# A graph network kernel on one core: layer 1's edges in one pass instead of two

## The edit

Layer 1's edges pass once, in 105 groups of 4 steps and 21 chunks of 5 groups. er is kept in float32 and brought by a float32 matmul of one float32 one-hot; el of the sources is added into the same PSUM bank by a matmul with the identity, in all steps, and no longer by VectorE. The gathered groups stay in an SBUF ring of 11 and are summed eight slots later, with a softmax by chunks as in layer 0 whose running sums are rescaled at chunk starts; the linear part of er is dropped, since it shifts all scores of a destination alike. The store of the groups and their read, the separate softmax and the separate aggregation go, and with them the key comparisons in `combine`. The 14 loads of the feed-forward's weights are issued in the feed-forward itself. The mixer's head statistics are taken partly while er is made and partly in the first slots, and its 25 tiles are mixed in slots 11 to 35. The loops are unrolled.

```diff
--- before.py
+++ after.py
@@ combine @@
-        keyS = ph.sb("key_scan", [GROUPS, 3, GROUP * P])
-            for o in range(3):
-                sp.dma_start(keyS[:, o, :], S.key_dram[o:o + STEPS * P].rearrange("(p e) -> p e", p=GROUPS)
-                             ).then_inc(ph["keys_in"], 16)
-            own = Own(dve, ph["dve_own"])
-            dve.wait_ge(ph["keys_in"], 48)
-            for n, o in ((0, 0), (1, 2)):
-                own(v.tensor_tensor(S.cut[:, n, :], keyS[:, 1, :], keyS[:, o, :], ALU.not_equal))
-            own.wait()
-            own(v.tensor_scalar(S.cut[:, :, :], S.cut[:, :, :], -BIG, None, ALU.mult))
-            own.wait()
-            for n in range(2):
-                own(v.tensor_reduce(S.row_cut[:, n:n + 1], S.cut[:, n, :], AX.X, ALU.min))
@@ gather_edges, onehot_T, softmax_weights, aggregate, score_and_mix_layer1: removed @@
@@ ffn_layer1 @@
+        @block.sync
+        def _(sp):
+            load(sp, ph)
+                if t == 0:
+                    pe.wait_ge(ph["weights_in"], 16 * S.ffn_loads)
+            act.wait_ge(ph["weights_in"], 16 * S.ffn_loads)
@@ new @@
+def score_mix_sum_layer1(nc, S, A):
+
+    LANES, CHUNK = 11, 5
+    GROUPS4 = STEPS // FOUR
+    STEPS_C = CHUNK * FOUR
+    CHUNKS = GROUPS4 // CHUNK
+    WEIGH, SUM = 7, 8
+    SLOTS1 = GROUPS4 + SUM
+    BLOCKS, MIX = 8, 11
+    THIRD_BANK = FOUR * (MIX + NODE_TILES + 2 - SUM)
...
+        er = ph.sb("er", [P, NODE_TILES, D])
+        got = ph.sb("el_of_sources", [P, LANES, FOUR, D + 1])
+        relB = ph.sb("rel_bcast", [P, 3, FOUR * P], BF16)
+        hot = ph.sb("dst_onehot_T", [P, 2, FOUR * P])
...
+        added_by_pe = lambda g, half: True
+        added_by_dve = lambda g, half: sum(not added_by_pe(k, m) for k in range(g + 1) for m in range(2)
+                                           if (k, m) <= (g, half))
+        z_bank = lambda g, half: g % 2 * 2 + half
+        z_of = lambda g, j: ps[:, z_bank(g, j // 2), j % 2 * D:(j % 2 + 1) * D]
+
+        def sums_bank(m):
+            return 4 + m % 2 if m < THIRD_BANK else 4 + (m - THIRD_BANK) % 3
+
+        def bank_used(m):
+            return max((n for n in range(max(0, m - 3), m) if sums_bank(n) == sums_bank(m)), default=None)
+
...
+        @block.gpsimd
+        def _(pool):
+            for g in range(GROUPS4):
+                if g >= LANES:
+                    pool.wait_ge(ph["sums_psum"], FOUR * (g - LANES + 1))
+                    pool.sem_inc(ph["gather_gate"], 1)
+                for j in range(FOUR):
+                    nc.gpsimd.indirect_dma_start(got[:, g % LANES, j, :], None, S.eltab_dram, bass.IndirectOffsetOnAxis(
+                        ap=S.srcX[:, g * FOUR + j:g * FOUR + j + 1], axis=0)).then_inc(ph[f"gathered{g % LANES}"], 16)
+
...
+            def magnitude(g, half):
+                if not group_ok(g):
+                    return
+                if added_by_pe(g, half):
+                    act.wait_ge(ph["z_psum"], 2 * g + half + 1)
+                else:
+                    act.wait_ge(ph["z_ready"], added_by_dve(g, half))
+                z = ps[:, z_bank(g, half), :]
+                a.activation(z, z, ACT.Abs).then_inc(ph["abs_ready"], 1)
+
+            def distances(g):
+                if not group_ok(g):
+                    return
+                if g:
+                    act.wait_ge(ph["hotw_ready"], g)
+                for j in range(FOUR):
+                    ins = a.activation(far[:, j, :], S.iota_row[:, :], ACT.Abs, scale=-1.0,
+                                       bias=S.relX[:, g * FOUR + j:g * FOUR + j + 1])
+                ins.then_inc(ph["distances"], 1)
+
+            def weigh(g):
+                if not group_ok(g):
+                    return
+                act.wait_ge(ph["distances"], g + 1)
+                act.wait_ge(ph["weights_ready"], g // CHUNK + 1)
+                if g >= 2:
+                    act.wait_ge(ph["sums_psum"], FOUR * (g - 1))
+                for j in range(FOUR):
+                    k = g % CHUNK * FOUR + j
+                    ins = a.activation(hotw[:, g % 2, j, :], far[:, j, :], ACT.Relu,
+                                       scale=minus[:, g // CHUNK % 2, k:k + 1],
+                                       bias=weight_ring[:, g // CHUNK % 2, k:k + 1])
+                ins.then_inc(ph["hotw_ready"], 1)
+
...
+            for s in range(SLOTS1):
+                if ends_chunk(s - 2):
+                    exps(s // CHUNK - 1)
+                magnitude(s, 0)
+                if s == WEIGH - 1:
+                    act.wait_ge(ph["prepared"], 1)
+                weigh(s - WEIGH)
+                magnitude(s, 1)
+                for piece in ACT_LATER.get(s, ()):
+                    heads(piece)
+                distances(s - WEIGH + 1)
+
...
+            def dots(g, half):
+                if not group_ok(g):
+                    return
+                dve.wait_ge(ph["abs_ready"], 2 * g + half + 1)
+                for j in range(2 * half, 2 * half + 2):
+                    k = g % CHUNK * FOUR + j
+                    ins = v.tensor_tensor_reduce(out=z_of(g, j), in0=z_of(g, j), in1=attn[:, :], scale=1.0, scalar=0.0,
+                                                 op0=ALU.mult, op1=ALU.add,
+                                                 accum_out=score_ring[:, g // CHUNK % 2, k:k + 1])
+                ins.then_inc(ph["dotted"], 1)
+
+            def scores(c):
+                x = score_ring[:, c % 2, :]
+                last = (c + 1) * CHUNK
+                dve.wait_ge(ph["dotted"], 2 * last)
+                for g in range(c * CHUNK, last):
+                    dve.wait_ge(ph[f"gathered{g % LANES}"], 16 * FOUR * (g // LANES + 1))
+                for g, h, n in parts(c):
+                    y = x[:, g % CHUNK * FOUR:(g % CHUNK + n) * FOUR].rearrange("p (g j) -> p g j", j=FOUR)
+                    own(v.tensor_tensor(y, y, got[:, h:h + n, :, D], ALU.add))
+                own.wait()
+                for g, h, n in parts(c):
+                    own(v.memset(got[:, h:h + n, :, D], 1.0))
+                v.tensor_tensor(x, x, S.penX[:, cols(c)], ALU.add).then_inc(ph["score_ready"], 1)
+
...
+            def chain(c):
+                R = STEPS_C
+                rc = row_cut[0:1, :, cols(c)]
+                dve.wait_ge(ph["score_psum"], c + 1)
+                if c:
+                    own(v.tensor_copy(carry[0:1, 0, 0:1], carry[0:1, 0, R:R + 1]))
+                own.wait()
+                own(v.tensor_tensor_scan(fwd[0:R, ::-1], cut[0:R, 0:P], score, -BIG, ALU.add, ALU.max))
+                own(v.tensor_tensor_scan(bwd[0:R, ::-1], cut[0:R, P:0:-1], score[:, ::-1], -BIG, ALU.add, ALU.max))
+                own.wait()
+                own(v.transpose(ends[:, 0, :], fwd[:, 0:32]))
+                own(v.transpose(ends[:, 1, :], bwd[:, 0:32]))
+                own.wait()
+                own(v.tensor_tensor_scan(carry[0:1, 0, 1:R + 1], rc[:, 0, :], ends[0:1, 0, 0:R], carry[0:1, 0, 0:1],
+                                         ALU.add, ALU.max))
+                own(v.tensor_tensor_scan(carry[0:1, 1, 0:R - 1][:, ::-1], rc[:, 1, R - 1:0:-1], ends[0:1, 1, R - 1:0:-1],
+                                         -BIG, ALU.add, ALU.max))
+                own.wait()
+                own(v.transpose(carryT[:, 0, :], carry[:, 0, :]))
+                own(v.transpose(carryT[:, 1, :], carry[:, 1, :]))
+
...
+            def add(g, j):
+                if not group_ok(g):
+                    return
+                if j == 0:
+                    blocks_of[g] = dst_blocks4(dve, S, g)
+                m = g * FOUR + j
+                sums = S.acc[:, bass.ds(blocks_of[g][j], 1), :]
+                dve.wait_ge(ph["sums_psum"], m + 1)
+                if m:
+                    dve.wait_ge(ph["added"], m)
+                new = ps[:, sums_bank(m):sums_bank(m) + 1, 0:D + 1]
+                if m % STEPS_C == 0:
+                    c = g // CHUNK
+                    dve.wait_ge(ph["weights_ready"], c + 1)
+                    ins = v.scalar_tensor_tensor(sums, sums, rescale[:, c % 2:c % 2 + 1], new, ALU.mult, ALU.add)
+                else:
+                    ins = v.tensor_tensor(sums, sums, new, ALU.add)
+                ins.then_inc(ph["added"], 1)
+
...
+            for t in range(NODE_TILES):
+                if t == 15:
+                    row_cuts()
+                er_row(t)
+                if t % 3 == 2:
+                    heads(EARLY[t // 3])
...
+            for s in range(SLOTS1):
+                add_rows(s, 0)
+                add(s - SUM, 0)
+                add_rows(s, 1)
+                add(s - SUM, 1)
+                dots(s, 0)
+                add(s - SUM, 2)
+                dots(s, 1)
+                if ends_chunk(s - 1):
+                    chain(s // CHUNK - 1)
+                add(s - SUM, 3)
+                onehot(s + 2)
+                if s % CHUNK == 3 and s < GROUPS4:
+                    cuts(s // CHUNK)
```

(125 more changed lines are left out.)

688 lines of the change are left out of this document (319 added, 369 removed).

## The computation

```python
def _L1_gnn_ref(feat, W_src, b_src, W_dst, b_dst, attn, src, dst):
    el = feat @ W_src + b_src
    er = feat @ W_dst + b_dst
    e = jax.nn.leaky_relu(el[src] + er[dst], 0.2)
    score = e @ attn
    smax = jax.ops.segment_max(score, dst, num_segments=N)
    ex = jnp.exp(score - smax[dst])
    ssum = jax.ops.segment_sum(ex, dst, num_segments=N)
    a = ex / ssum[dst]
    return jax.ops.segment_sum(el[src] * a[:, None], dst, num_segments=N)
```

## The kernel as it stood

| | |
|---|---|
| median of 3 runs | 2438.73 us (2437.36 to 2447.24) |
| the profiled execution's own time | 2443.55 us |
| its span | 2441.8 us |
| TensorE busy, matmul | 1840.3 us, 75% |
| VectorE busy | 1390.3 us, 57% |
| ScalarE busy | 1005.4 us, 41% |
| GpSimd busy | 1124.4 us, 46% |
| mean granted TensorE clock | 0.827 |

### One profiled run, no edit

The page is one execution under the profiler, slowest core; times in us unless marked ns, Lnnn a source line. Parts: engine busy times, 40 slices in busy tenths (PEclk is TensorE's granted clock), DMA queues, the critical chain, the costliest instruction groups (busy, mean ns, idle before and its releaser), DMA issues. The chain is left out here.

```text
span 2441.8 us, 41782 instructions
## 1 busy us (share of the span) xinstructions
PE 1840.3 (75%) x10078; PEld 1441.9 (59%) x10079; DVE 1390.3 (57%) x4647; ACT 1005.4 (41%) x2705; POOL 1124.4 (46%) x1583
## 2 busy tenths in 40 slices
PE   4888877787864999999755555555665389968996
PEld 3466656665543999999614444433444267757874
DVE  6568876677656111111145488777767677763433
ACT  2466567777621333333201222222222289945540
POOL 1757777666300111111180377777777468820000
PEclk7998888888875999999857787556777589989995
DMA  5635444444206555555331378888888489920001
GB/s 153 143 102 135 125 129 122 109 117 119 58 33 198 173 185 182 177 189 174 108 95 63 88 230 239 223 235 225 233 230 235 131 262 280 282 87 1 1 1 53
DMA packets 248808, 361.80 MB, mean 148 GB/s; under 512 B 36630, under 2 KB 203568, under 8 KB 248684
## 3 DMA queue, kind: packets, MB, share of 16 engines
q1 hardware_dynamic: 139000, 173.01, 23.1%
q0 software_dynamic: 45408, 124.48, 20.2%
q10 hardware_dynamic: 64276, 62.81, 7.5%
HBM read 284.30 MB, written 75.90 MB: 148 GB/s over the span
## 5 line engine op out<-in xcount | busy, mean ns | idle before, releaser
L2250 POOL DMA_INDIRECT re_mix_sum_xn_of_sources<-h_table,src_by_step x420 | 404.7, 964 | 229.9 <-issue 115.8
L507 POOL DMA_INDIRECT score_mix_el_of_sources<-el_table,score_mix_gather_idx x420 | 409.0, 974 | 117.6 <-issue 115.4
L1706 PE MATMUL ps<-er_parts,score_mix_dst_onehot_T 128*128 x1260 | 270.3, 371 | 169.6 <-DVE score_mix_dots L1618 151.5
L2769 PE MATMUL ps<-re_mix_sum_xn_of_sources,_mix_sum_weighted_onehot 128*128 128x257 f32 x840 | 295.5, 454 | 41.2 <-DVE edge_sums L2487 37.0
L1535 ACT ACTIVATE ps<-ps 128x1280 f32<-128x1280 f32 x84 | 102.6, 1222 | 415.7 <-DVE ps L1609 415.7
L1706 PEld LDWEIGHTS ps<-er_parts,score_mix_dst_onehot_T 128*128 128x128 bf16 x1260 | 132.2, 120 | 230.6 <-issue 187.4
L1163 ACT ACTIVATE experts_hidden_T<-ps,experts_g_b_b 128x128 f32<-128x128 f32 x448 | 127.9, 369 | 270.4 <-PE ps L1206 270.4
L2487 DVE TENSOR_TENSOR edge_sums<-edge_sums,ps 128x257 f32 x399 | 166.7, 418 | 125.6 <-PE ps L2769 94.5
L1206 PEld LDWEIGHTS ps<-experts_xe_T,experts_expert_w 128*128 128x128 f32 x1792 | 210.9, 194 | 5.3 <-ACT experts_hidden_T L1163 1.2
L1206 PE MATMUL ps<-experts_xe_T,experts_expert_w 128*128 128x128 f32 x1792 | 211.5, 277 | 1.8 <-DVE experts_xe_T L1132 1.8
L726 PE MATMUL ps<-aggregate_step_rows,ggregate_weighted_onehot 128*128 128x257 f32 x840 | 195.5, 391 | 17.1 <-DVEq L704 15.1
(11 more groups left out here) (468 smaller groups left out, 3420.5 us busy)
## 6 DMA issues: line engine op xcount, KB each, us to landing
experts_expert_w<-in_eW SPq DMA_DIRECT2D x56, 1024.0 KB, 5.0
rows_by_step<-score_mix_el_of_sources ACTq DMA_DIRECT2D x84, 640.0 KB, 4.4
aggregate_step_rows<-rows_by_step SPq DMA_DIRECT2D x84, 640.0 KB, 5.6
score_mix_sum_rel_bcast<-rel_by_step_rows SPq DMA_DIRECT2D x84, 160.0 KB, 3.3
score_mix_rel_bcast<-rel_by_step_rows SPq DMA_DIRECT2D x84, 160.0 KB, 4.4
expert_w<-in_eW SPq DMA_DIRECT2D x8, 1024.0 KB, 12.2
y_by_slot<-experts_y_rows ACTq DMA_DIRECT2D x56, 128.0 KB, 1.7
re_mix_sum_xn_of_sources<-h_table,src_by_step POOLq DMA_INDIRECT x420, 2.9
```

Of the source, the lines that this page charges most:

```text
L507: nc.gpsimd.indirect_dma_start(got[:, h, j, :], None, table, bass.IndirectOffsetOnAxis(ap=idx[:, h, j:j + 1], axis=0)).then_inc(ph[f"gathe ...
L1706: mm(z(half)[:, j * D:(j + 1) * D], hot_j, S.er3[:, bass.ds(b, 1), m, :].squeeze(1), start=m == 0, stop=m == 2)
L2250: nc.gpsimd.indirect_dma_start(got[:, g % LANES, j, :], None, S.htab_dram, bass.IndirectOffsetOnAxis(ap=S.srcX[:, g * GROUP + j:g * GROUP ...
L2769: mm(ps[:, sums_bank(m), 0:D + 1], hotw[:, g % 2, j, :], got[:, g % LANES, j, :], start=True, stop=True).then_inc(ph["sums_psum"], 1)
```

## On the chip

Run time went down by 2.6%.

| | before | after |
|---|---|---|
| median | 2439.14 us (2437.36 to 2447.24) | 2376.98 us (2372.61 to 2385.76) |
| ratio, 95% interval | | 0.9743 (0.9707 to 0.9780) |
| profiled execution, span | 2441.8 us | 2370.9 us |
| instructions | 41782 | 38264 |
| data moved by DMA | 361.80 MB | 251.62 MB |

What follows compares the result with a forecast made beforehand. TensorE, no longer the gathers, was to bound the edges: 751 us against 812, 61 less; combining 12 less, projection 3 less, feed-forward 7 more, so 2439 became 2370, then 2360 us with shorter steady slots; range 2300 to 2425.

Steps and rivals of the forecast that it cites:

- The gathers stop being the bound: Layer 1's edge slots: four gathers at 1.25 us each take 5.0 us a group and no longer bound; TensorE will.
- 24 float32 matmul instructions set the floor of a slot: Merged edge pass: six float32 matmul instructions a step at 0.233 us each at full clock, so TensorE needs 5.6 us a group.
- VectorE's bursts make one slot in five long: Merged edge pass: VectorE's work comes in bursts of one slot in five, and TensorE can run only about a slot ahead.
- 6.5 us a slot, 683 us in all: Merged edge pass of layer 1: 105 slots at 6.5 us, giving 683 us.
- VectorE, put at 4.9 us a slot: Merged edge pass: dots, sums, one-hot and a fifth of a chunk's softmax take VectorE 4.9 us a slot.
- a shorter steady part: Merged edge pass: slots a little shorter in the steady part, used to lower the forecast from 2370 to 2360 us.
- The unadjusted sum, 2370: Whole kernel: 2439 - 61 - 12 - 3 + 7 = 2370 us, before the allowance for shorter steady slots.
- The rival with TensorE's clock near 0.85: Edge stage: bursts leave the clock near 0.85, slot 7.3 us, stage 835 us, kernel 2450 us; no chance of its own given.
- The tail of eight slots: End of layer 1's edge stage: the last eight slots take 20 us.
- Dropping the keys from the combining: Combining the experts: 7.0 us of waiting for keys and some 5 of VectorE work go, 12 us less.
- The separate softmax: Layer 1's edges, between first and second pass: the global softmax takes about 45 us and is removed.
- Moving the weights' loads: Feed-forward: its weights are now loaded inside it, 7 us more.

## Review

### Why the prediction was right, and which of its terms were off

The prediction was 2360 us with a range of 2300 to 2425; the kernel takes 2377. A slot is one turn of the merged pass, in which each engine does its share of one group of four steps; the mixer's 25 tiles are mixed in slots 11 to 35.

**The main cause.** The kernel is 62 us faster by the medians (ratio 0.9743, 0.9707 to 0.9780), and 71 by the two profiled executions, because a second pass of 198 us and a softmax of 31 us were folded into a first pass in which TensorE had been idle 43% of the time. The first pass grew for it, from 533 us to 685, and a tail of 31 us was added, so the edge part of layer 1 went from 815 us to 764. That is 51 of the 71 us; most of the rest is work around it that the merged form no longer needs, 7 us at the start of the combining and 7 before the feed-forward. The 198 us could not vanish whole, since their 840 matmul instructions and those that add el are now TensorE's work in the slots.

**The gathers stop being the bound: right.** The prediction put four gathers at 5.0 us a slot. In after GpSimd waits 204 us for TensorE's sums, and slots take 6.5 us. The gathers are a near second, though: with el left out of the scores, 1.7 us less for TensorE a slot, the kernel was only 33 us faster (105 x 1.7 would be 179), and TensorE then waited 49.3 us in 400 us for gathers, against 15.5. It also waited 43.6 us for one-hots, against 15.6, and ran at clock 0.93 instead of 0.99.

**24 float32 matmul instructions set the floor of a slot: right, the price slightly high.** The prediction took 0.233 us for one, 5.6 us a slot. In the trace they follow one another every 0.215 us, and the quietest slots take 5.3 us. The Trainium skill, page FP8 and Floating Point Precision, section TensorE Precision Notes, says that true float32 makes four passes through the array. By an estimate from that page, four passes of 256 columns, at one column a period of 2.4 GHz, are 0.427 us. The trace agrees: a product of 256 columns is recorded as two instructions, 0.43 us in sum at a granted clock of 0.99.

**VectorE's bursts make one slot in five long: right, and shown.** Four added scans, 1.4 us of VectorE work a chunk and 29 us in all, cost 60 us in the chain's slot (2437 us) and 13 us in a quiet slot (2390 us, whose interval overlaps that of the kernel after). VectorE's total work is the same in both, so it does not set the pace; where the work stands does. That the cost is twice the work was not foreseen. TensorE waited more, 69.1 us before its er products instead of 46.3, and its granted clock fell from 0.99 to 0.94, by which the same 2520 matmul instructions were recorded with 803 us instead of 775. The way it reaches TensorE is seen in the trace of after. TensorE waits in one stretch of 400 us (us in total, times, longest):

```profile
PE ps L2912 <- DVE ore_mix_sum_dst_onehot_T L2685: 15.6, 11, 1.4
PE ps L2912 <- DMA re_mix_sum_el_of_sources<-el_table,src_by_step: 15.5, 19, 2.5
PE ps L2925 <- DVE _mix_sum_scores_of_chunk L2719: 5.7, 11, 0.7
PE ps L2896 <- DVE x L2677: 5.1, 5, 2.3
```

The first of these lines, in one place, on TensorE and then on VectorE:

```profile
start us, us, engine line op out<-in xcount [idle before <-releaser]
...
1883.42 0.59 PE L2946 MATMUL ps<-re_mix_sum_el_of_sources,ance_and_weighted_onehot 128*128 128x257 f32 x2
1885.43 0.69 PE L2912 MATMUL ps<-score_mix_sum_er,ore_mix_sum_dst_onehot_T 128*128 x2 [1.41 <-DVE ore_mix_sum_dst_onehot_T L2685]
```

```profile
1882.83 0.41 DVE L2738 TENSOR_TENSOR_SCAN core_mix_sum_max_forward<-score_mix_sum_cuts,ps 20x128 f32<-20x128 f32 x1
...
1884.42 0.16 DVE L2750 STREAM_TRANSPOSE score_mix_sum_carry_cols<-score_mix_sum_carry_rows 32x32 f32<-32x32 f32 x1
1884.51 0.38 DVE L2795 TENSOR_TENSOR xn_then_edge_sums<-xn_then_edge_sums,ps 128x257 f32 x1
1884.81 0.48 DVE L2685 TENSOR_SCALAR ore_mix_sum_dst_onehot_T<-score_mix_sum_rel_bcast,iota_col 128x512 f32<-128x512 bf16 x1
```

TensorE's last sum starts at 1883.42; the next er product waits for the one-hot, which VectorE makes only after nine small operations of the chain and an edge sum. With the one-hot made ahead of the chain this wait fell from 15.6 us to 2.0 in 400 us, and the kernel took 2362 us by the median (ratio 0.9693, 0.9663 to 0.9724, which overlaps after's). Most of it reappeared as waits for the exponentials and for gathers, so the one-hot is one of several ties between the engines, not the only one. With the chain left out the kernel took 2341 us.

**6.5 us a slot, 683 us in all: 685 were measured, in part by luck.** The prediction added 0.9 us for the bursts to a floor of 5.6 and had no term for the mixing. In the trace the slots behind the mixing take 6.3 us on the mean, 5.2 of it 24 instructions at 0.215, and the 25 slots with mixing 7.2, about 21 us more in all. VectorE, put at 4.9 us a slot, was busy 4.4 (276 us in 400). The floor that was too high paid for the mixing that was left out. The reason given for taking 10 us off at the end, a shorter steady part, does not follow: the steady slots are shorter, but those with mixing are longer, so the mean was already the right one. The unadjusted sum, 2370, is the nearer one.

**The rival with TensorE's clock near 0.85 did not occur.** The granted clock is 0.99 where the engine is busy 89%:

```profile
1600.00:2000.00 400.00, 356.61 (x1574) 287.69 (x1573) 275.92 (x1098) 243.48 (x639) 236.35 (x249) 0.99 0.39 103
```

Before, it was 0.69 in a pass in which the engine was busy 57%. The Trainium skill, TensorE: Matmul & The Clock Gate, section What's actually happening, says that the engine is slowed by default and that activity releases it; these stretches agree, both ways. The experiments fit this too: with four more scans in the chain's slot, and in the two kernels in which TensorE was busy 70%, the clock was 0.93 to 0.94. So the fill that costs TensorE time also keeps the clock near full, without which 24 instructions would not fit in 5.3 us; and in these runs more waiting came with a lower clock.

**Terms that were off.** The tail of eight slots took 31 us, not 20: ScalarE, not TensorE, sets it, with 1.28 and 1.65 us for the four distances and four weighted one-hots of a group, after a wait of 5.3 us for the last exponentials. Dropping the keys from the combining gave 7.2 us, not 12, because only 2.8 us of VectorE's work on the keys, not 5, stood before GpSimd's first operation, and of the 9.8 us from the last expert row to that operation 2.6 remain as the passage from one stage to the next. The separate softmax, put at about 45 us, took 31; the total of 812 us was read off as a whole, so this does not enter the sum. Moving the weights' loads was put at 7 us; they hold one kind of matmul for 2.9 us, and the feed-forward as a whole takes 266 us against 267. Not foreseen was the second half of the sums, whose final addition of 6.9 us is gone. These errors are -6.6 us for the sums, -7.9 for the loads, +4.8 for the keys and +11 for the tail: they nearly cancel, and the total hides them.

**The part of the change that costs.** That TensorE adds el in all steps is not what made the kernel faster. With VectorE adding it instead, in the same single pass, the kernel took 2362 us (ratio 0.9675, 0.9651 to 0.9700), 15 us less, where I had expected 10 to 35 us more. TensorE is the fuller of the two engines, above all in the slots with mixing, which fell from 7.2 to 6.7 us.

**What stays open.** No run undid the merging itself or gave back a single part of it. That it saves 51 us is read from the stages of the two traces; what the unrolled loops and the float32 er contribute was not run by itself. What the slots with mixing cost beyond TensorE's own work was not run by itself; the trace has 24.6 us of waits there for VectorE to read the single PSUM bank into which the tiles are mixed. Nor was a split of el's addition between the two engines run.

### What to carry to other kernels

When two passes are merged, price a slot of the merged pass on every engine, and then ask where each engine's occasional work falls: a microsecond in a slot where another engine waits for what stands behind it cost twice its length here, in part because TensorE's clock fell with the waiting, and about half of its length two slots later. Put what another engine waits for ahead of long chains in program order, and follow where the freed wait goes. Work that can run on either of two engines was better placed here on the one that is less busy in the fullest slots.

### What the runs showed of the hardware

- A float32 matmul of 256 columns is two instructions, each 0.215 us apart at clock 1.00, with the weight loads (0.19 us) hidden beside them. In before the three bfloat16 parts and the small product for the linear term took 0.66 to 0.67 us a step in two thirds of the steps that followed one another without a wait, about 0.5 in most others and 0.35 in a few, at a mean granted clock of 0.69. The float32 form, 0.43 us at clock 1.00, is cheaper than what before mostly paid, though not than its quickest steps, and needs no er in three parts.
- Adding into PSUM by a float32 matmul with the identity costs TensorE 0.43 us for 128x256. VectorE's addition of 128x512, two steps at once, took 0.69 us in the kernel that used it, 0.35 a step.
- The granted clock was 0.69 in the old first pass, in which TensorE was busy 57%, and 0.93 and 0.94 in the two kernels in which TensorE does not add el and was busy 70% of the same 400 us. That was not free: the er products and sums were recorded with 560 and 557 us there, against 520 in after.
